# Rounded first-layer weights of four experts in dead query tiles, a shared residue on VectorE, query transposes in fp32r

## What was changed

Four parts. (1) Query terms and the identity beside them are fp32r tiles, and the 128 query transposes run in fp32r. (2) The rounded weights of routed experts 0 to 3 go ahead into the dead tiles q_hi and q_lo, instead of those of 0 and 1 into q_hi alone. (3) Around the gates TensorE gets both halves of the first layers of experts 2 and 3 ahead of the gates' transposes, and expert 4's after them; both shared second layers stand behind the wait for the copied gates. In the tail of attention the last values and their transposes come earlier. (4) The residue of shared expert -2 moves from GpSimd to VectorE, behind the gates; ScalarE's and GpSimd's orders follow, and the choice of groups for half 0 is cut in two around the norm's Newton step.

```diff
-        q_lo = sb("q_lo", [P, B - DIRECT, E_DIM])
+        q_lo = sb("q_lo", [P, B - DIRECT, E_DIM], F32R)
-        qsplit = [sb(f"qsplit{n}", [P, HEADS, TERMS, HD]) for n in range(2)]
+        qsplit = [sb(f"qsplit{n}", [P, HEADS, TERMS, HD], F32R) for n in range(2)]
+        ident_r = sb("ident_r", [P, P], F32R)
-        w1_ahead = [q_hi[:, n, :].rearrange("p (c m) -> p c m", c=C) for n in range(4)]
+        w1_ahead = [q[:, n, :].rearrange("p (c m) -> p c m", c=C) for q in (q_hi, q_lo) for n in range(4)]
...
-                    last = pe.transpose(ps[:, 4, j * P:(j + 1) * P], cols[:, at:at + P], ident)
+                    last = pe.transpose(ps[:, 4, j * P:(j + 1) * P].bitcast(F32R), cols[:, at:at + P], ident_r[:, :])
...
-                    last = pe.transpose(ps[:, 6, g * P:(g + 1) * P], cols[:, at:at + P], ident)
+                    last = pe.transpose(ps[:, 6, g * P:(g + 1) * P].bitcast(F32R), cols[:, at:at + P], ident_r[:, :])
...
@@ TensorE, after the last batch
                 if n == 6:
-                    values(last_b, 0)
-            pe.wait_ge(fold_loaded, 16)
-            turn_logits(0)
+                    pe.wait_ge(fold_loaded, 16)
+                    turn_logits(0)
+            values(last_b, 0)
+            values(last_b, 1)
             layer1(0, -2, 0)
-            values(last_b, 1)
+            turn_values(last_b)
             pe.wait_ge(t2_copied, KVH * B)
             layer1(0, -1, 0)
-            turn_values(last_b)
             turn_tokens(2)
...
-            layer1(0, 2, 0)
-            pe.wait_ge(logit_ready, 2)
-            layer2(0, -2)
+            for j in range(2, AHEAD):
+                for h in range(2):
+                    layer1(0, j, h)
 
             pe.wait_ge(gate_ready, 2)
-            pe.wait_ge(relu_done, 4)
             for b in range(B):
-                last = pe.transpose(ps[0:EXPERTS, 6 + b // 4, (b % 4) * P:(b % 4 + 1) * P], gate[:, b, :], ident)
+                last = pe.transpose(ps[0:EXPERTS, 2 * (b // 4), (b % 4) * P:(b % 4 + 1) * P], gate[:, b, :], ident)
                 if b % 4 == 3:
                     last.then_inc(gateT_done, 1)
-            layer1(0, 2, 1)
-            layer2(0, -1)
+            for h in range(2):
+                layer1(0, AHEAD, h)
             for h in range(2):
                 pe.wait_ge(gateT_ready[h], 1)
-            for h in range(2):
-                layer1(0, 3, h)
-
-            for h in range(2):
-                layer1(0, 4, h)
+            layer2(0, -2)
+            layer2(0, -1)
...
@@ ScalarE, around the gates
             act_hi_of(0, -2)
-            w1_hi_of(0, 2)
             relu_half_of(3, 1)
             shared_act(1)
-            w1_hi_of(0, 3)
             act_hi_of(0, -1)
-            w2_hi_of(0, 0)
-            square_of(0, 0)
-            eng.wait_ge(gateT_done, 1)
-            eng.activation(gateT[:, 0:HALF], ps[0:EXPERTS, 6, :], ACT.Copy).then_inc(gateT_ready[0], 1)
-            square_of(0, 1)
             relu_of(0, 2)
             w1_hi_of(0, 4)
-            square_of(0, 2)
+            square_of(0, 0)
             relu_of(0, 3)
             w1_hi_of(0, 5)
+            eng.wait_ge(gateT_done, 1)
+            eng.activation(gateT[:, 0:HALF], ps[0:EXPERTS, 0, :], ACT.Copy).then_inc(gateT_ready[0], 1)
+            square_of(0, 1)
+            square_of(0, 2)
+            w2_hi_of(0, 0)
             square_of(0, 3)
             act_hi_of(0, 0)
...
@@ VectorE
+            activation_lo(0, -2)
+            dve.wait_ge(gateT_done, 2)
+            dve.tensor_copy(gateT[:, HALF:], ps[0:EXPERTS, 2, :]).then_inc(gateT_ready[1], 1)
             activation_lo(0, -1)
-            dve.wait_ge(gateT_done, 2)
-            dve.tensor_copy(gateT[:, HALF:], ps[0:EXPERTS, 7, :]).then_inc(gateT_ready[1], 1)
...
@@ GpSimd
             w1_lo_of(0, 0)
             power(1, slice(B // 2, B - 2), 4).then_inc(power_ready, 1)
+            w1_lo_of(0, 1)
             residual(B - 2)
+            w1_lo_of(0, 2)
             residual(B - 1)
             power(1, slice(B - 2, B), 5).then_inc(power_ready, 1)
-            w1_lo_of(0, 1)
-            pool.wait_ge(act_hi_ready, 1)
-            pool.tensor_tensor(act_lo[0][:, :], act[0][:, :], act_hi[0][:, :].bitcast(F32), ALU.subtract).then_inc(act_ready, 1)
-            w1_lo_of(0, 2)
             w1_lo_of(0, 3)
-            w2_lo_of(0, 0)
             w1_lo_of(0, 4)
             w1_lo_of(0, 5)
+            w2_lo_of(0, 0)
```

More of the change, by code:

```diff
@@ L162, in xattn_moe_kernel @@
         vec = sem("vec")
+        ident_ready = sem("ident_ready")
         ln1_stat_ready, ln1_ready = sem("ln1_stat_ready"), sem("ln1_ready")
@@ L217, in goes_by_halves, with is_ahead @@
             return isinstance(i, int) and expert(i, j) < AHEAD
+        def is_ahead(i, j):
+            return isinstance(i, int) and SHARED <= expert(i, j) < SHARED + AHEAD
         def w1_parts(i, j):
-            if goes_by_halves(i, j) and j >= 0:
+            if is_ahead(i, j):
                 return w1_ahead[2 * j], w1_ahead[2 * j + 1]
@@ L441, in _ @@
             pe.wait_ge(consts_loaded, 16)
+            pe.wait_ge(ident_ready, 1)
             pe.wait_ge(cleared, 2)
@@ L639, in attention @@
                 if b == B - 1:
+                    w1_hi_of(0, 0)
                     xT_hi_of(0)
@@ L650, in attention @@
                 if b == B - 1:
-                    w1_hi_of(0, 0)
+                    w1_hi_of(0, 1)
                     xT_hi_of(1)
@@ L661, in w1_hi_of @@
                 eng.wait_ge(w1_loaded[j % 2], 16 * (turn(i, j) + 1))
-                if isinstance(i, int) and AHEAD <= expert(i, j) < AHEAD + 2:
-                    eng.wait_ge(l1_done, expert(i, j) - AHEAD + 1)
-                elif not goes_by_halves(i, j):
+                if is_ahead(i, j):
+                    eng.wait_ge(q_split_ready, B - DIRECT)
+                elif isinstance(i, int) and AHEAD <= j < AHEAD + 2 and i == 0:
+                    eng.wait_ge(l1_done, j - AHEAD + 1)
+                elif j >= 0:
                     eng.wait_ge(l1_done, expert(i, j) - 1)
-                elif j >= 0:
-                    eng.wait_ge(q_split_ready, B - DIRECT)
                 eng.activation(w1_parts(i, j)[0][:, :, :], w1_raw[j % 2][:, :, :], ACT.Copy).then_inc(w1_hi_ready, 1)
@@ L722, in _ @@
             eng.wait_ge(cleared, 1)
-            eng.activation(warm[:, :], qsplit[0][:, 0, 3, 0:1], ACT.Exp)
+            eng.activation(warm[:, :], qsplit[0][:, 0, 3, 0:1].bitcast(F32), ACT.Exp)
             for n in range(EARLY):
                 k_hi_of(n)
+            eng.activation(ident_r[:, :], ident, ACT.Copy).then_inc(ident_ready, 1)
             eng.wait_ge(q_norm_ready, 2)
@@ L728, in _ @@
             for term in (0, 2):
-                eng.activation(qsplit[1][:, :, term, :].bitcast(F32R), xn[:, 1, :].rearrange("p (h d) -> p h d", d=HD),
+                eng.activation(qsplit[1][:, :, term, :], xn[:, 1, :].rearrange("p (h d) -> p h d", d=HD),
                                ACT.Copy).then_inc(q_second_hi_ready, 1)
@@ L758, in _ @@
             values_of(B - 2)
-            weights_of(B - 1, range(3, 6))
+            weights_of(B - 1, range(3, 5))
             logitT_of(0)
-            weights_of(B - 1, range(6, KV))
+            weights_of(B - 1, range(5, KV))
+            w1_hi_of(0, 2)
             expz_of(0)
             values_of(B - 1)
-            w1_hi_of(0, 1)
             relu_half_of(0, 0)
@@ L768, in _ @@
             relu_half_of(2, 0)
+            w1_hi_of(0, 3)
             relu_half_of(3, 0)
@@ L856, in split_hi @@
                 dve.wait_ge(q_norm_ready, b + 1)
-                dve.tensor_copy(qsplit[p][:, :, 0, :].bitcast(F32R), normed(b)).then_inc(vec, 1)
+                dve.tensor_copy(qsplit[p][:, :, 0, :], normed(b)).then_inc(vec, 1)
                 steps[0] += 1
             def split_dup(b, p):
-                dve.tensor_copy(qsplit[p][:, :, 2, :].bitcast(F32R), normed(b))
+                dve.tensor_copy(qsplit[p][:, :, 2, :], normed(b))
             def split_lo(b, p):
                 dve.wait_ge(vec, steps[0])
-                dve.tensor_tensor(qsplit[p][:, :, 1, :], normed(b), qsplit[p][:, :, 0, :], ALU.subtract) \
+                dve.tensor_tensor(qsplit[p][:, :, 1, :], normed(b), qsplit[p][:, :, 0, :].bitcast(F32), ALU.subtract) \
                    .then_inc(q_first_ready, 1)
@@ L968, in next_queries @@
                     dve.wait_ge(t2_done, KVH)
-                    dve.memset(qsplit[0][:, :, 3, 0:2], 0.0)
+                    dve.memset(qsplit[0][:, :, 3, 0:2].bitcast(F32), 0.0)
                     split_hi(2, 0)
@@ L1042, in group_scores, with left_groups @@
                                        second[:, gs].rearrange("p (b g) -> p b g", g=ROUTE_GROUPS), ALU.add))
-            def best_groups(h):
+            def left_groups(h):
                 bs, gs, each = bounds(h)
@@ L1053, in best_groups @@
                 link(last)
+            def best_groups(h):
+                bs, gs, each = bounds(h)
```

(16 more changed lines are left out.)

## The program it belongs to

```python
x = x + _L0_xattn_ref(_layernorm(x), ctx_512, ctx_512)      # softmax(q k / sqrt(8)) v, groups of 4 query heads
x = x + _L0_ffn_ref(_layernorm(x), Wr, br, W1, W2, Ws1, Ws2)

# _L0_ffn_ref
s = sigmoid(xf @ Wr.T + br)                                 # 1024 tokens x 32 experts
group_w = top_k(s.reshape(T, 8, 4), 2)[0].sum(-1)
top_g = top_k(group_w, 4)[1]                                # 4 of 8 groups stay
idx = top_k(masked, 6)[1]                                   # 6 experts a token
gate = w / w.sum() * 2.5
for w1, w2, g in (W1, W2, gate.T):
    acc = acc + g[:, None] * (square(relu(xf @ w1.T)) @ w2.T)
out = square(relu(xf @ Ws1.T)) @ Ws2.T + acc
```

## Baseline

| | |
|---|---|
| measured, median of 3 | 304.22 us (304.19 to 305.14) |
| profiled execution | 304.02 us, span 302.2 us |
| TensorE busy | 282.7 us (94%) |
| ScalarE, VectorE, GpSimd busy | 193.4, 179.5, 103.4 us |
| granted TensorE clock, mean | 0.983 |

### Profiler output for the unedited kernel

One profiled execution on the slowest core, in us unless ns is written; L12 is line 12 of the kernel. 1 busy time (PEld: TensorE's weight loads), 2 busy tenths in 40 slices (PEclk: granted clock), 3 DMA queues, 4 the chain that ended last, 5 costly groups with the idle time before them and its releaser, 6 DMA issues.

```text
span 302.2 us, 4393 instructions
## 1 busy us (share of the span) xinstructions
PE 282.7 (94%) x1328; PEld 211.2 (70%) x1328; DVE 179.5 (59%) x312; ACT 193.4 (64%) x306; POOL 103.4 (34%) x167
## 2 busy tenths in 40 slices
PE   8869889999999577999999999999999999999994
PEld 6536545665546355878888888888888888888773
DVE  2967868777956866059355464463553553644764
ACT  4187878888884262677765766666657657666721
POOL 2682465435140113136332333233223323321350
PEclk9987999999999997999999999999999999999999
DMA  6700000002000001366554363353453443573003
GB/s 202 300 3 23 14 16 18 15 15 79 0 17 3 17 1 35 82 228 195 158 169 142 106 190 122 121 179 116 127 186 104 145 168 107 178 253 104 17 21 139
DMA packets 18574, 31.11 MB, mean 103 GB/s; under 512 B 2912, under 2 KB 13280, under 8 KB 18432
## 3 DMA queue, kind: packets, MB, share of 16 engines
q1 hardware_dynamic: 18416, 30.68, 31.8%
q10 hardware_dynamic: 144, 0.26, 0.2%
HBM read 28.96 MB, written 1.18 MB: 100 GB/s over the span
## 4 chain that ended last, share of the span: by engine, by line
PE 80%; DVE 7%; issue 3%; POOL 3%; DMA 3%; ACT 2%; DVEq 0%; SPq 0%; ACTq 0%; POOLq 0%
PE ps L514 30%; PE ps L482 27%; PE ps L358 6%; PE ps L377 5%; PE ps L390 5%; PE ps L368 2%; PE ps L344 2%; DMA x_all<-x_in 1%; DMA gate_bc<-gate_scratch 1%; PE ps L399 1%; DVE act L1122 1%; POOL act_lo L1299 1%; POOL ln_rstd L1198 1%; PE ps L454 1%; PE ps L463 1%
## 5 line engine op out<-in xcount | busy, mean ns | idle before, releaser
L1127 DVE TENSOR_TENSOR act_lo<-act,act_hi 128x1024 fp32r<-128x1024 f32 x31 | 38.3, 1234 | 67.1 <-ACT act_hi L710 67.1
L482 PE MATMUL ps<-xT_hi,w_hi 128*128 128x512 f32 x128 | 51.4, 402 | 3.4 <-POOL w_lo L1221 3.4
L1122 DVE TENSOR_TENSOR act<-probs,gate_bc 128x1024 f32<-128x1024 f32 x30 | 45.1, 1505 | 13.7 <-DMA gate_bc<-gate_scratch 10.5
L893 DVE TENSOR_REDUCE shift<-ps 128x4 f32<-128x512 f32 x64 | 43.3, 686 | 15.4 <-PE ps L358 14.3
L1227 POOL TENSOR_TENSOR w_lo<-w_raw,w_hi 128x256 fp32r<-128x256 f32 x34 | 29.5, 868 | 63.6 <-ACT w_hi L676 63.6
L514 PE MATMUL ps<-act_hi,w_hi 128*128 128x512 f32 x128 | 50.6, 396 | 0.5 <-POOL w_lo L1227 0.3
L482 PE MATMUL ps<-xT_hi,w_lo 128*128 128x512 f32 x128 | 51.1, 399 | 0.0
L482 PE MATMUL ps<-xT_lo,w_hi 128*128 128x512 f32 x128 | 51.0, 399 | 0.0
L514 PE MATMUL ps<-act_lo,w_hi 128*128 128x512 f32 x128 | 50.4, 394 | 0.0
L514 PE MATMUL ps<-act_hi,w_lo 128*128 128x512 f32 x128 | 50.1, 391 | 0.0
L1221 POOL TENSOR_TENSOR w_lo<-w_raw,w_hi 128x256 fp32r<-128x256 f32 x32 | 30.1, 942 | 57.8 <-ACT w_hi L668 57.8
(11 more groups left out here) (135 smaller groups left out, 372.9 us busy)
## 6 DMA issues: line engine op xcount, KB each, us to landing
gate_bc<-gate_scratch SPq DMA_DIRECT2D x30, 512.0 KB, 3.9
w_raw<-w_in SPq DMA_DIRECT2D x68, 128.0 KB, 2.1
v_all<-v_in SPq DMA_DIRECT2D x1, 1024.0 KB, 10.4
krep<-gate_scratch SPq DMA_DIRECT2D x2, 512.0 KB, 5.3
out<-x_all SPq DMA_DIRECT2D x4, 256.0 KB, 2.3
x_all<-x_in SPq DMA_DIRECT2D x1, 768.0 KB, 6.8
krep<-krep_in SPq DMA_DIRECT2D x1, 768.0 KB, 8.2
k_pad<-k_hi SPq DMA_DIRECT2D x48, 16.0 KB, 1.8
```

Source lines behind the costliest of these rows:

```text
L482: last = pe.matmul(ps[:, bank, :], w[:, c, :], xt[:, c, toks], start=k == 0, stop=k == 3 * C - 1)
L893: dve.tensor_reduce(shift[:, n, :], ps[:, n % 2, :].rearrange("p (k t) -> p k t", k=KV4), AX_X, ALU.max, negate=True).then_inc(s_reduced, 1)
L1122: dve.tensor_tensor(act[j % 2][:, :], hid[:, slot, :], gates, ALU.mult).then_inc(act_done, 1)
L1127: dve.tensor_tensor(lo, act[j % 2][:, :], hi.bitcast(F32), ALU.subtract) \
```

## Measured

Slower: a run takes 0.67% more time than it did.

The change makes the kernel slower: 305.66 us median of 8 runs (305.02 to 308.55) against 304.22 us (303.14 to 305.57). The ratio is 1.0067, 95% interval 1.0035 to 1.0098, so 1 to 3 us, a small loss. The profiled execution took 307.95 us, 2.3 us above its kernel's median; its mean granted clock is 0.954, that of five of the other 7 runs 0.963 to 0.971. What it shows of the clock is therefore larger than in the usual run.

A forecast was written before the change was run, and what follows sets the result against it. TensorE is full in attention and from expert 0's second layer on, so when that layer starts counts. 304.2 us minus 1.5 (attention) and 0.8 (gates) gave 301.9 us, within 298.5 to 305.5.

The forecast's parts named there:

- The first wait: Before expert 2's first layer: TensorE's 3.44 us idle, about 1.7 us lost at half clock and the mask's 2.48 us go.
- When TensorE reaches the gates' transposes: At the gates: with weights ready ahead and the residue elsewhere, TensorE reaches their transposes near 117 us instead of 121.
- The queue's wait: DMA queue behind the gates' store: waits for layer2(-2)'s end, about 123.8 us; loads near 125.7 us against 126.5.
- Loads to the second layer: Gates' loads to expert 0's second layer: 4.16 us load, 1.24 product, about 2.5 splitting; start near 133.8 us.
- The clock behind the new idle time: Ahead of expert 0's second layer: TensorE idle from near 129.3 us; low clock after it may cost up to 1.7 us.
- The sum: Whole kernel: 304.2 - 1.5 for attention - 0.8 for the gates (net 0.5 to 1 us earlier) = 301.9 us.
- The transposes: Attention, 32 groups of four query transposes: fp32r saves nothing up to 6 us; 1.5 us counted.
- The strongest way to the other side: Attention: each fp32r transpose follows its weight load's 0.19 us instead of 0.09, giving 309 us; slower overall had chance 0.19.

## Looking back

### Why the prediction was wrong

The prediction was 301.9 us, within 298.5 to 305.5, and faster. Measured were 305.66 us, a ratio of 1.0067 (1.0035 to 1.0098): slower, and 0.2 us outside the range. The path that it drew, through the queue, is the one measured. What failed is the clock of TensorE: what half clock behind the moved idle time costs was all but left out of the sum (at most 0.2 us of it is in), and it cost 2.3 us, and the stretch near the router was taken at full clock.

**The main cause** of the loss is a wait in the DMA queue, 5.3 us of TensorE's time, and the half clock behind it. In the changed kernel the loads of the gates stand in the DMA queue behind the load of expert 2's second weights, which needs expert 0's second weights to be split, which needs the end of shared expert -2's second layer. The change moved that second layer behind the gates' transposes and a first layer. (In the kernel before, expert 2's second weights were issued right behind the gates' store, at 123.6 us, and the loads waited for expert 6's first weights.) The gates were stored 2.1 us earlier (121.1 against 123.2 us), but their loads were issued 1.3 us later (127.8 against 126.5). TensorE, which had done its work ahead sooner, waited 5.3 us and then ran expert 0's second layer at half clock, 5.2 us from start to start instead of the 2.8 of the kernel before. With only the queue's order altered, so that the gates' loads follow their store, the changed kernel took 298.02 us instead of 305.66. With the shared second layer brought forward one place it took 303.62 us, with the loads issued 7.3 us behind the transposes instead of 8.8.

Step by step:

- **The first wait.** The prediction said that TensorE's 3.44 us of waiting and the mask's 2.48 us beside GpSimd's residue would go. They went: no wait stands there, and the mask takes 0.29 us. Right.
- **When TensorE reaches the gates' transposes.** Said: near 117 us, with the saving in attention taken off apart from that. Measured: 119.1 us in the profiled execution, though attention had already given 1.9 us. From the router's first half to these transposes it took 34.1 us, and 34.2 in the kernel before, where a gain of 4 us was forecast. This step failed because the prediction let the stretch near the router run at full clock, as before. The change put expert 1's weights ahead, and with that moved TensorE's idle time: before, waits of 2.5 and 1.6 us around the router stood apart, with six matmuls of 512 columns and four transposes between them (1.5 us); after, waits of 1.8 and 2.1 us have only four transposes between them, and the clock was half from 100.5 to 110.7 us. In three more traces with the same instructions in this stretch it was half for about 10, 7 and 3.4 us. With zero matmuls in these two waits the clock stayed full, the stretch took 30.0 us, so that the forecast 4 us came, and the kernel took 303.86 us.
- **The queue's wait.** Said: the loads wait for the end of the shared second layer, at 123.8 us, and are issued near 125.7. The mechanism is the one measured; its times were too early, 125.4 and 127.8 us, mainly by the step above.
- **Loads to the second layer.** Said: about 8.1 us from issue (125.7 to 133.8). Measured: 8.5 us. From the gates' transposes to this layer that makes 16.8 us said; it took 17.3, and 16.8 in the run with zero matmuls. Right.
- **The clock behind the new idle time.** Said: it may cost up to 1.7 us, and it was then all but left out of the sum: a start at 133.8 us instead of 134.8 is 1.0 us, of which 0.8 were counted; with the 1.7 us it would be 0.7 us later. This is the term that was mis-sized. It cost 2.3 us (5.2 instead of 2.8 us for the twelve matmuls). The trace of before had a price for it: at and behind the wait of 3.44 us the first nine matmuls started over 3.7 us instead of 2.1.
- **The sum.** In the profiled execution attention gave 1.9 us and the stretch up to the gates' transposes 0.1; the one up to expert 0's second layer cost 3.6 us more and its matmuls 2.3: 3.9 us later, where the spans differ by 4.0. For the usual execution an estimate takes the middle stretch from the two traces with a shorter half clock (2.1 and 2.6 us gained) and 3.1 to 3.6 us for the next: 0.9 to 1.9 us later, and the medians differ by 1.4. Either fall of the clock by itself, 2.3 us here and 1.8 us by the zero matmuls, is more than this 1.4 us, the second only just.
- **The transposes.** Said: a saving of 1.5 us, with nothing to show whether fp32r is faster. The four transposes start over 0.29 us instead of 0.36, and the router's first half starts at 85.0 us instead of 86.8; with fp32 put back in the changed kernel it starts at 87.0, and the kernel took 307.44 us. Near in size (1.9 to 2.1 us), but by luck in part: the 1.5 us was a choice between nothing and 6 us. The strongest way to the other side that was named, fp32r transposes slower than fp32 and 309 us, didn't happen; the time got slower by the queue and the clock.

On the clock, the Trainium skill, page TensorE: Matmul & The Clock Gate, section Part 1, says that the array runs throttled by default and that activity releases it, and that the moment of the change varies from run to run. By that rule TensorE's idle time should bring a fall on and filler work should hold it off, and the trace agrees: 0.57 granted from 100 to 112 us without the zero matmuls and 1.00 with them. How long the low clock lasts varied too: behind the same two waits it was half for about 10, 10, 7 and 3.4 us in four executions.

What stays open: how much the kernel before would gain from the same order in the queue wasn't run. Its loads were issued 3.35 us behind the store, against 1.98 us with the loads at once, but TensorE still had work then and waited only 0.2 us ahead of expert 0's second layer, so the estimate from these rows is a few tenths of a us. By it the order of the queue was worth next to nothing before the change, and 7.6 us after it. How much of the usual run's time goes to the clock near the router is known only by the 1.8 and 1.55 us that the zero matmuls gave back.

### What to carry to other kernels

Where a change brings a result forward, follow what stands ahead of its load in the queue: one transfer whose buffer is freed late holds all behind it, and the gain turns into a wait. Put transfers on the critical path first in an in-order queue, and those that wait for buffers behind them. When idle time of TensorE is moved, look at whether two waits now stand together, and price what follows at half clock. A cost that the working names as "up to" belongs into the sum with some part of its size. Where work can't be had, matmuls of zeros can hold the clock (here they gave 1.55 to 1.8 us).

### What the runs showed of the hardware

- At full clock, transposes of 128 by 128 in fp32r start about 0.07 us apart, against 0.09 us in fp32 (0.29 and 0.36 us for four); size and order are the same.
- Waits of 1.8 and 2.1 us with 0.8 us of transposes between them were followed by half clock for about 10, 10, 7 and 3.4 us in four executions, while 2.5 and 1.6 us with 1.5 us of matmuls and transposes between them left it full in two traces (the kernel before, with fp32 and with fp32r transposes).
- VectorE's mask of 128 elements took 2.48 us beside a GpSimd subtraction of 1024 elements (2.35 us) that had started 0.02 us ahead of it. Its twin in the same trace, with GpSimd idle, took 0.29 us, and so did both once the subtraction was off GpSimd.
